# The edge pass of a graph layer: source logits added by TensorE in the turn of the logits, and the leaky step made on turned logits by VectorE and ScalarE together

## The chip, the cores and the metric

The kernel runs on one NeuronCore of one Trainium2 chip. The metric is device time of one execution in microseconds; the median of three runs stands for a kernel. The engines named below are TensorE (PE; its weight loads are PEld), VectorE (DVE), ScalarE (ACT), GpSimd (POOL, which issues the gathers here) and SyncE (SP, which issues the other transfers).

## The reference, cut to what matters

A graph attention layer and a linear attention are added to 6250 node rows of 256, then a mixture of experts follows. The change lies in the graph attention over 100,000 edges, sorted by target:

```
alpha = einsum(h_src, a_src) + einsum(h_dst, a_dst)          # one logit per edge and head, 8 heads
enc   = relu(edge_attr @ edge_W.T + edge_b)
alpha = alpha + sum(enc * h_dst)
alpha = where(alpha >= 0, alpha, 0.2 * alpha)                # the leaky step
amax  = segment_max(alpha, dst)
ex    = exp(alpha - amax[dst])
denom = segment_sum(ex, dst)
out   = segment_sum(h_src * ex / denom, dst)
```

## The kernel before, in words

`edge_pass` walks the edges in 55 batches (`NBATCH`) of 8 windows of 256 edges, that is 16 visits (`VB`) of 128 edges each. Five instruction streams, one for each engine, are written out by hand; they meet through semaphores, and each engine takes its own stream strictly in order. 48 of the batches lie in a loop of 4 turns with 12 batches written out in each (`TURNS`, `LONG`); the others stand before and behind it. In one batch `n` every stream goes through four quarters, `q` = 0 to 3, and works on up to three generations of data at once:

- of batch `n` (new): PE makes the edge encodings (`encode`) and fetches the target rows with one-hot matmuls (`fetch`); ACT takes the encodings out of PSUM (`encoded`); DVE multiplies the two (`multiply`, twice a quarter) and sums over 33 columns a head (`reduce`, once a quarter), which gives `alpha` with the edges on the partitions;
- of batch `n-1` (met): the logits get the part of the source rows (`add_sources`) and the leaky step (`leak`), PE turns them into PSUM with (visit, head) on the partitions and the edges along the free axis (`turn_logits`, tile `ps_alpha`, a part of the bank `ps_misc`), and DVE runs two maximum scans over them (`scans`), joins what neighbouring visits say (`across_visits`), and subtracts the maximum (`shifted`); ACT makes the exponentials, PE turns them back (`turn_back`);
- of batch `n-2` (old): DVE weighs the gathered source rows (`weigh`), PE collects them by target (`collect`) and joins them with the sums so far (`join`), DVE and ACT put them back into the sums `k.acc`, a part of `arena` (`accumulate` on DVE, `store` on ACT), and DVE fades the first tile's older sums (`fade_first`).

The order around the change, by engine and quarter:

- DVE, q = 0: `weigh`, `accumulate`, two `multiply`, `add_sources(n-1)`, `fade_first(n-2)`, `leak(n-1)`, `reduce`. q = 1: `weigh`, `accumulate`, `one_hot`, two `multiply`, `scans(n-1)`, `reduce`. q = 2 has `across_visits`, q = 3 `first_rows`.
- `fade_first` waits for `stored`, that is for ACT's `store(n-3, 3)` of the same quarter; that one waits for PE's `join(n-3, 3)`, which stands behind both `fetch` of the quarter in PE's stream.
- PE, q = 0: `encode` and `fetch` twice, `meet_fades`, `join`, two `collect`. q = 1: `encode` and `fetch` twice, `turn_logits(n-1)`, `join`, two `collect`. The first `join` of a quarter waits for the `accumulate` of DVE just before it; at the end of q = 3 stands `turn_back`.
- ACT, q = 0: `encoded`, `sources(n+1)`, two `distances`, `encoded`, two `distances`, `store`, `hot_rows`. `sources` copies the row numbers of batch `n+1` for the gather. q = 1 is the same without `sources`.
- POOL: `gather(n)` issues 16 indirect transfers, one a visit, into one of three buffers `rows`. It waits for the row numbers (`idx_ready`), and for each four visits until the batch three earlier has been weighed.

Each row of `rows` has 264 columns of features and behind them 8 source logits, one a head (`ROW:RG`). At the start of the pass the gathers of three batches can run ahead.

Of the kernel before, what the change touches and what calls it, by code (L numbers as in the profile page):

```python
# [25 lines left out]
P = 128  # L26
# [620 lines left out]
def edge_pass(nc, k):  # L647


    with ExitStack() as ctx:  # L650
# [14 lines left out]
        onehot_f = sb("onehot_f", [P, 8, P])  # L665
        fwd = sb("fwd", [P, P])
# [25 lines left out]
        logits_step, logits_ready, turned, best_step, ends_ready, ends_met = (  # L692
            sem("logits_step"), sem("logits_ready"), sem("logits_turned"), sem("best_step"), sem("ends_ready"), sem("ends_met"))
# [73 lines left out]
        def _(act):  # L767
# [5 lines left out]
            act.sem_inc(logits_ready, 3)  # L773
# [18 lines left out]

            def sources(n, s):
                act.wait_ge(logits_ready, n + 1)
                nc.scalar.copy(src_idx[s][:, :], k.src_col[:, bass.ds(n * VB, VB)]).then_inc(idx_ready, 1)
# [25 lines left out]
            def batch(n, j, new, met, old, ahead):  # L821
                older = not (isinstance(n, int) and n < 3)
                for q in range(4):
# [40 lines left out]
            batch(1, 1, True, True, False, False)  # L864
            batch(2, 2, True, True, True, True)
            with act.Fori(0, TURNS) as it:
                for j in range(LONG):
                    batch(it * LONG + (3 + j), j % 3, True, True, True, True)
            for n in range(TAIL, NBATCH):
                batch(n, n % 3, True, True, True, n < NBATCH - 1)  # L870
            batch(NBATCH, NBATCH % 3, False, True, True, False)
            batch(NBATCH + 1, (NBATCH + 1) % 3, False, False, True, False)
# [4 lines left out]
        def _(pe):  # L877
# [110 lines left out]
        def _(dve):  # L988
# [1209 lines left out]
```

## Time and profile before

| what | us |
|---|---|
| median of 3 runs | 2570.81 (2569.75 to 2572.03) |
| the profiled execution's own time | 2573.8 |
| its span, first to last instruction | 2572.0 |
| DVE busy in the span | 1749.0 (68%) |
| PE busy in the span | 2190.1 (85%) |
| ACT busy in the span | 1259.5 (49%) |
| POOL busy in the span | 1252.2 (49%) |

The profiled execution took 2573.8 us, 3.0 us above the median of the runs; 1.8 us of it lie outside the span. The edge pass reaches from about 366 us to 1576 us of the span, the gate and the experts take the rest. Shares over the whole span mix stages with different limits, so the edge pass is read from stretches of its own. In the timeline a row gives start, length, engine, line, operation, tiles, and in brackets the idle time before it with what ended it. Two DVE instructions in a row start up to 0.08 us before the end of the one before where the second need not wait for the first, so the cost of an instruction in a full stream is the distance of two starts, not its length.

### The profile page before, as it was taken

How to read it: one execution, taken by the hardware profiler on the slowest of the kernel's cores; microseconds unless marked ns; L12 is line 12 of the kernel's file. 1: busy time of each engine (PE TensorE's matmuls, PEld its weight loads, DVE VectorE, ACT ScalarE, POOL GpSimd, SP SyncE). 2: the span in 40 equal slices, each digit the busy share in tenths (PEclk: the TensorE clock that was granted, in tenths of full speed). 3: DMA queues.
4: the chain of work that ended last, by engine and by line, in shares of the span. 5: the costliest groups of instructions: out<-in, count | busy, mean ns of one | idle time of the engine just before them, and what ended most of it. 6: DMA issues, size and time to landing. Idle time of an engine off the chain costs nothing. (4 is left out here: it accounts for less than half of the span.)

```text
span 2572.0 us, 56690 instructions
## 1 busy us (share of the span) xinstructions
PE 2190.1 (85%) x13054; PEld 1716.7 (67%) x13055; DVE 1749.0 (68%) x3755; ACT 1259.5 (49%) x3297; POOL 1252.2 (49%) x1412
## 2 busy tenths in 40 slices
PE   0397767999899989998898997888999999999994
PEld 0265445666566656666666664477899898989983
DVE  4688968999899989998998997662333333333331
ACT  0165635666566656665666664532333333333331
POOL 3022027777777767776776751053334333333331
PEclk9998889999999999999999998898999999999997
DMA  8234057777777767776778764742222222222224
GB/s 213 72 142 130 3 167 236 225 226 225 213 221 223 221 197 218 223 221 197 216 225 236 219 180 133 225 159 57 37 33 35 35 34 37 33 36 34 36 35 114
DMA packets 236048, 367.82 MB, mean 143 GB/s; under 512 B 48176, under 2 KB 183868, under 8 KB 235514
## 3 DMA queue, kind: packets, MB, share of 16 engines
q0 software_dynamic: 63232, 155.47, 25.5%
q1 hardware_dynamic: 164797, 200.65, 25.3%
q10 hardware_dynamic: 7788, 9.19, 1.2%
q8 instruction: 75, 1.23, 0.2%
q14 instruction: 156, 1.27, 0.2%
HBM read 316.04 MB, written 61.97 MB: 147 GB/s over the span
## 5 line engine op out<-in xcount | busy, mean ns | idle before, releaser
L757 POOL DMA_INDIRECT rows<-h_rows,row_idx x880 | 837.6, 952 | 320.2 <-issue 290.9
L913 PE MATMUL ps_sum<-weighted,onehot_f 128*128 128x264 f32 x1760 | 446.4, 397 | 0.1
L1962 PE MATMUL e_ps_ht<-e_rows_t,w_now 128*128 128x128 f32 x3360 | 401.8, 278 | 0.0
L1962 PEld LDWEIGHTS e_ps_ht<-e_rows_t,w_now 128*128 128x128 f32 x3360 | 386.9, 193 | 5.6
L1926 POOL DMA_INDIRECT node_out<-e_out,node_row x105 | 178.4, 1699 | 435.4 <-ACT e_out L2006 317.8
L898 PE MATMUL ps_hd<-hd,onehot 128*128 128x264 bf16 x2640 | 377.5, 280 | 10.7 <-DMA hd<-hd_part_rows 4.2
L913 PEld LDWEIGHTS ps_sum<-weighted,onehot_f 128*128 128x128 f32 x1760 | 319.4, 192 | 91.0 <-ACT arena L819 42.4
L1972 PE MATMUL e_ps_y<-arena,hidden_t 128*128 x1680 | 379.9, 379 | 0.0
L782 ACT ACTIVATE enc<-ps_enc 128x512 f32<-128x512 f32 x440 | 262.2, 596 | 213.3 <-PE ps_enc L885 209.3
L1972 PEld LDWEIGHTS e_ps_y<-arena,hidden_t 128*128 128x128 f32 x1680 | 311.0, 190 | 39.3
L1002 DVE TENSOR_TENSOR prod<-enc,ps_hd 128x528 f32<-128x528 f32 x440 | 289.3, 696 | 21.5 <-PE ps_hd L898 19.7
L790 ACT ACTIVATE away<-iota_row,local_col 128x128 f32<-128x128 f32 x880 | 300.1, 392 | 0.5 <-issue 0.2
L898 PEld LDWEIGHTS ps_hd<-hd,onehot 128*128 128x128 bf16 x2640 | 258.1, 99 | 60.2 <-issue 13.9
L1015 DVE TENSOR_TENSOR weighted<-rows,ps_misc 128x1056 f32<-128x1056 f32 x220 | 274.2, 1247 | 28.7 <-PE ps_misc L938 15.2
L1007 DVE TENSOR_REDUCE alpha<-prod 128x32 f32<-128x1056 f32 x220 | 273.7, 1244 | 0.1
L2069 DVE TENSOR_SCALAR hidden_t<-e_ps_ht,b_cols 128x128 f32<-128x128 f32 x420 | 118.2, 344 | 224.1 <-PE e_ps_ht L1962 224.1
L2006 ACT ACTIVATE e_out<-e_ps_y,row_weight 128x256 f32<-128x256 f32 x105 | 49.8, 474 | 399.5 <-PE e_ps_y L1972 399.5
L919 PE MATMUL ps_sum<-arena,ident 128*128 x440 | 157.0, 439 | 74.9 <-DVE arena L1026 61.7
L885 PE MATMUL ps_enc<-enc_w,ea_t 128*128 128x256 bf16 x880 | 173.2, 279 | 33.2 <-issue 16.7
L819 ACT COPY arena<-ps_sum 128x264 f32 x220 | 83.4, 379 | 226.5 <-PE ps_sum L919 226.5
L2052 DVE TENSOR_SCALAR e_rows<-e_rows 128x256 f32<-128x256 f32 x106 | 43.7, 412 | 189.2 <-DMA e_rows<-x_rows,from_row_now 189.2
L2074 DVE COPY w_now<-w_t 128x1024 f32 x106 | 74.2, 700 | 130.0 <-issue 129.9
(373 smaller groups left out, 2829.0 us busy)
## 6 DMA issues: line engine op xcount, KB each, us to landing
hd<-hd_part_rows SPq DMA_DIRECT2D x440, 198.0 KB
loc_row<-local_rows SPq DMA_DIRECT2D x110, 256.0 KB, 4.3
w_raw<-in_W SPq DMA_DIRECT2D x16, 1024.0 KB, 5.5
rows<-h_rows,row_idx POOLq DMA_INDIRECT x880
hd_part_rows<-h_parts SPq DMA_DIRECT2D x49, 198.0 KB, 2.0
h_rows<-h_row SPq DMA_DIRECT2D x49, 136.0 KB, 1.7
base_rows<-base_ring SPq DMA_DIRECT2D x49, 128.0 KB, 1.7
g_base<-base_rows SPq DMA_DIRECT2D x7, 896.0 KB
```

The costliest lines, as they stand in the source:

```text
L757: pool.indirect_dma_start(rows[s][:, v, :], None, k.h_rows[:, :], bass.IndirectOffsetOnAxis(ap=src_idx[s][:, v:v + 1], axis=0)).then_inc(r ...
L782: nc.scalar.activation(enc[:, p % 2].rearrange("p v (h d) -> p v h d", d=HW)[:, :, :, 0:D], ps_enc[:, :, :].rearrange("p v (h d) -> p v h ...
L790: nc.scalar.activation(away[:, v, :], k.iota_row[:, :], ACT.Abs, scale=-1.0, bias=k.local_col[:, bass.ds(n * VB + (4 * q + v), 1)]).then_i ...
L885: last = nc.tensor.matmul(ps_enc[:, v, :], ea_t[half][:, c:c + P], k.enc_w[:, :], start=True, stop=True)
L898: last = nc.tensor.matmul(ps_hd[:, 2 * (p % 2) + v, 0:ROW], onehot[half][:, c:c + P], hd[p % 4][:, i * ROW:(i + 1) * ROW], start=i == 0, s ...
L913: last = nc.tensor.matmul(ps_sum[p % 2][:, 0:ROW], onehot_f[:, b, :], weighted[:, b, :], start=v == 0, stop=v == 1 and p % 2 == 0)
L1002: nc.vector.tensor_tensor(prod[:, b:b + 2, :], enc[:, p % 2], ps_hd[:, 2 * (p % 2):2 * (p % 2) + 2, 0:ROW], ALU.mult).then_inc(prod_done, 1)
L1007: nc.vector.tensor_reduce(alpha[:, s, 4 * q:4 * q + 4, :].rearrange("p v h -> p (v h)"), heads(prod[:, b:b + 4, :].rearrange("p v c -> p ( ...
L1015: nc.vector.tensor_tensor(weighted[:, b:b + 4, :].rearrange("p v (h d) -> p v h d", d=HW), rows[s][:, 4 * q:4 * q + 4, 0:ROW].rearrange("p ...
L1926: pool.indirect_dma_start(k.node_out[:, :], bass.IndirectOffsetOnAxis(ap=node_row[s][:, 0:1], axis=0), out[s][:, :], None, compute_op=ALU. ...
L1962: last = nc.tensor.matmul(ps_ht[n][:, m * P:(m + 1) * P], w1[s][:, 2 * a + n, m * P:(m + 1) * P], rows_t[s][:, a * P:(a + 1) * P], start=a ...
L1972: last = nc.tensor.matmul(ps_y[s][:, 0:C], hidden_t[s][:, m, :], k.w2_t[:, bass.ds(e * 4 + m // 2, 1), (m % 2) * C:(m % 2 + 1) * C], start ...
```

## The change

`add_sources` and `leak` are gone from DVE. In their place:

- ACT copies the 8 source logits of each edge out of the gathered rows into a dense tile `own` (`own_logits`, q = 0, before the second pair of `distances`), once the gathers have landed;
- PE's turn is now two fp32 matmuls into the same PSUM tile, `alpha` against the identity and then `own` against the identity, the second adding to the first;
- ACT makes a fifth of the turned logits (`fifths`, q = 1, before the second pair of `distances`) into `fifth`;
- DVE takes the maximum of the turned logits and their fifth into `leaky` (`leak`, q = 1, just before the scans), and the first scan and the subtraction read `leaky` in SBUF in place of `ps_alpha` in PSUM;
- `sources(n+1)` goes from q = 0 to q = 1 in ACT's stream, and loses its wait.

```
@@ edge_pass, scalar
+            def own_logits(m, s, turn):
+                act.wait_ge(rows_in[s], turn * (16 * VB) + 16 * VB)
+                act.wait_ge(turned, m)
+                nc.scalar.copy(own[:, :, :], rows[s][:, :, ROW:RG]).then_inc(own_ready, 1)
+
+            def fifths(m):
+                act.wait_ge(turned, m + 1)
+                act.wait_ge(leaky_ready, m)
+                nc.scalar.activation(fifth[:, :], ps_alpha[:, :], ACT.Copy, scale=0.2).then_inc(fifth_ready, 1)
+
             def sources(n, s):
-                act.wait_ge(logits_ready, n + 1)
                 nc.scalar.copy(src_idx[s][:, :], k.src_col[:, bass.ds(n * VB, VB)]).then_inc(idx_ready, 1)
...
-                        if ahead and q == 0 and pair == 0:
+                        if met and q == 0 and pair == 1:
+                            own_logits(n - 1, (j + 2) % 3, turn if j > 0 else turn - 1)
+                        if ahead and q == 1 and pair == 0:
                             sources(n + 1, (j + 1) % 3)
+                        if met and q == 1 and pair == 1:
+                            fifths(n - 1)
@@ edge_pass, tensor
             def turn_logits(m, s):
-                pe.wait_ge(logits_ready, m + 4)
-                pe.wait_ge(shifted_ready, m + 3)
+                pe.wait_ge(reduced, m * 4 + 6)
+                pe.wait_ge(leaky_ready, m)
                 pe.wait_ge(weighted_ready, m * 4 + 10)
-                nc.tensor.transpose(ps_alpha[:, :], alpha[:, s].rearrange("p v h -> p (v h)"), k.ident[:, :]).then_inc(turned, 1)
+                nc.tensor.matmul(ps_alpha[:, :], alpha[:, s].rearrange("p v h -> p (v h)"), k.ident[:, :], start=True, stop=False)
+                pe.wait_ge(own_ready, m + 1)
+                nc.tensor.matmul(ps_alpha[:, :], own[:, :, :].rearrange("p v h -> p (v h)"), k.ident[:, :], start=False, stop=True).then_inc(turned, 1)
@@ edge_pass, vector
-            def add_sources(m, s, turn):
-                dve.wait_ge(rows_in[s], turn * (16 * VB) + 16 * VB)
-                dve.wait_ge(reduced, m * 4 + 6)
-                nc.vector.tensor_tensor(alpha[:, s], alpha[:, s], rows[s][:, :, ROW:RG], ALU.add).then_inc(logits_step, 1)
-
-            def leak(m, s):
-                dve.wait_ge(logits_step, m + 1)
-                nc.vector.scalar_tensor_tensor(alpha[:, s], alpha[:, s], 0.2, alpha[:, s], ALU.mult, ALU.max).then_inc(logits_ready, 1)
+            def leak(m):
+                dve.wait_ge(fifth_ready, m + 1)
+                nc.vector.tensor_tensor(leaky[:, :], ps_alpha[:, :], fifth[:, :], ALU.max).then_inc(leaky_ready, 1)
...
-                nc.vector.tensor_tensor_scan(fwd[:, :], reset[:, 0:P], ps_alpha[:, :], FAR, ALU.add, ALU.max).then_inc(best_step, 1)
+                nc.vector.tensor_tensor_scan(fwd[:, :], reset[:, 0:P], leaky[:, :], FAR, ALU.add, ALU.max).then_inc(best_step, 1)
...
-                nc.vector.tensor_tensor(shifted[:, :], ps_alpha[:, :], best[:, :], ALU.subtract).then_inc(shifted_ready, 1)
+                nc.vector.tensor_tensor(shifted[:, :], leaky[:, :], best[:, :], ALU.subtract).then_inc(shifted_ready, 1)
...
-                    if met and q == 0:
-                        add_sources(n - 1, s1, turn if j > 0 else turn - 1)
                     if q == 0 and old:
                         fade_first(n - 2, tiles[0])
                         first = tiles
-                    if met and q == 0:
-                        leak(n - 1, s1)
                     if met and q == 1:
+                        leak(n - 1)
                         scans(n - 1, s1, turn if j > 0 else turn - 1)
```

DVE's stream at the end of q = 0, first before and then of the changed kernel (`prod` is written by `multiply`, `arena` by `fade_first`, L1039 is `add_sources`, L1043 the old `leak`, L1007 and L1025 `reduce`; REGISTER_ALU and ISA are register work of the sequencer):

```order
L1002 TENSOR_TENSOR prod<-enc,ps_hd 128x528
L1038 REGISTER_ALU
L1039 TENSOR_TENSOR alpha<-alpha,rows2 128x128
L1033 REGISTER_ALU
L1033 ISA
L1033 SCALAR_TENSOR_TENSOR arena<-ps_misc,not_first,arena 128x264
L1043 SCALAR_TENSOR_TENSOR alpha<-alpha 128x128
L1005 REGISTER_ALU
L1007 TENSOR_REDUCE alpha<-prod 128x32
```

```order
L1020 TENSOR_TENSOR prod<-enc,ps_hd 128x528
L1051 REGISTER_ALU
L1051 ISA
L1051 SCALAR_TENSOR_TENSOR arena<-ps_misc,not_first,arena 128x264
L1023 REGISTER_ALU
L1025 TENSOR_REDUCE alpha<-prod 128x32
L1033 TENSOR_TENSOR weighted<-rows1,ps_misc 128x1056
L1044 TENSOR_TENSOR arena<-arena,ps_sum0 128x264
L1011 TENSOR_SCALAR onehot1<-loc_row1,iota_col 128x1024
L1016 REGISTER_ALU
L1017 REGISTER_ALU
L1020 TENSOR_TENSOR prod<-enc,ps_hd 128x528
```

Two instructions of 128 columns, one ahead of `fade_first` and one behind it, have left q = 0; in q = 1, behind the second `prod`, there is now the row `L1056 TENSOR_TENSOR leaky<-ps_misc,fifth 128x128` ahead of the scan.

ACT's stream in q = 0 from the first `encoded` on, before and changed (`enc` is `encoded`, `row_idx` is `sources`, `away` is `distances`, `arena` is `store`):

```order
L782 ACTIVATE enc<-ps_enc 128x16x32
L795 ISA
L795 COPY row_idx1<-src_col 128x16
L789 REGISTER_ALU
L790 ISA
L790 ACTIVATE away<-iota_row,local_col 128x128
L790 ISA
L790 ACTIVATE away<-iota_row,local_col 128x128
L780 REGISTER_ALU
L782 ACTIVATE enc<-ps_enc 128x16x32
L790 ISA
L790 ACTIVATE away<-iota_row,local_col 128x128
```

```order
L785 ACTIVATE enc<-ps_enc 128x16x32
L792 REGISTER_ALU
L793 ISA
L793 ACTIVATE away<-iota_row,local_col 128x128
L793 ISA
L793 ACTIVATE away<-iota_row,local_col 128x128
L783 REGISTER_ALU
L785 ACTIVATE enc<-ps_enc 128x16x32
L799 COPY own_logits<-rows1 128x128
L793 ISA
L793 ACTIVATE away<-iota_row,local_col 128x128
L793 ISA
```

The copy of the source logits now stands ahead of the last two `away`, behind which the `store` of the quarter follows in both; the copy of the row numbers has gone a quarter back.

## Rows read from the trace of the kernel before

**Rows 1.** The page, part 2: the span in 40 equal slices, busy tenths.
```profile
DVE  4688968999899989998998997662333333333331
```
**Rows 2.** The waits, 500 to 1400 us: waiter <- releaser: us in total, times, longest.
```profile
DVE arena L1033 <- ACT arena L819: 25.8, 41, 1.2
```
**Rows 3.** The timeline of DVE, 1009 to 1034 us: start, length, instruction [idle before].
```profile
1011.84 0.28 DVE L1039 TENSOR_TENSOR alpha<-alpha,rows 128x128 f32<-128x128 f32 x1
1012.71 0.49 DVE L1033 SCALAR_TENSOR_TENSOR arena<-ps_misc,not_first,arena 128x264 f32 x1 [0.59 <-ACT arena L819]
1013.12 0.28 DVE L1043 SCALAR_TENSOR_TENSOR alpha<-alpha 128x128 f32<-128x128 f32 x1
1013.32 1.25 DVE L1007 TENSOR_REDUCE alpha<-prod 128x32 f32<-128x1056 f32 x1
...
1015.64 0.42 DVE L1026 TENSOR_TENSOR arena<-arena,ps_sum 128x264 f32 x1
...
1016.43 1.30 DVE L1002 TENSOR_TENSOR prod<-enc,ps_hd 128x528 f32<-128x528 f32 x2
1017.66 0.41 DVE L1049 TENSOR_TENSOR_SCAN fwd<-visit_masks,ps_misc 128x128 f32<-128x128 bf16 x1
1018.10 0.42 DVE L1051 TENSOR_TENSOR_SCAN best<-visit_masks,fwd 128x128 f32<-128x128 bf16 x1
...
1026.37 0.42 DVE L1026 TENSOR_TENSOR arena<-arena,ps_sum 128x264 f32 x1
...
1033.70 0.49 DVE L1033 SCALAR_TENSOR_TENSOR arena<-ps_misc,not_first,arena 128x264 f32 x1 [0.59 <-ACT arena L819]
```
**Rows 4.** The timeline of PE, 1005 to 1022 us.
```profile
1006.23 0.71 PE L919 MATMUL ps_sum<-arena,ident 128*128 x2 [0.89 <-DVE arena L1026]
...
1011.03 0.71 PE L919 MATMUL ps_sum<-arena,ident 128*128 x2
...
1015.78 0.33 PE L926 MATMUL ps_misc<-ident,alpha 128*128 128x128 f32 x1 [0.23 <-DVE weighted L1015]
1016.40 0.71 PE L919 MATMUL ps_sum<-arena,ident 128*128 x2 [0.29 <-DVE arena L1026]
...
1021.12 0.41 PE L931 MATMUL ps_misc<-visit_ends,same_h 128*128 128x32 f32 x2 [0.20 <-DVE weighted L1015]
```
**Rows 5.** The timeline of PE, 2003 to 2007 us, in the experts.
```profile
2003.41 3.74 PE L1962 MATMUL e_ps_ht<-e_rows_t,w_now 128*128 128x128 f32 x32
```
**Rows 6.** The timeline of ACT, 1009 to 1018 us.
```profile
1009.81 0.20 ACT L795 COPY row_idx<-src_col 128x16 uint32 x1
...
1010.98 0.69 ACT L790 ACTIVATE away<-iota_row,local_col 128x128 f32<-128x128 f32 x2
1011.99 0.38 ACT L819 COPY arena<-ps_sum 128x264 f32 x1 [0.33 <-PE ps_sum L919]
...
1017.36 0.38 ACT L819 COPY arena<-ps_sum 128x264 f32 x1 [1.27 <-PE ps_sum L919]
```
**Rows 7.** Groups by line and form, 500 to 1400 us, DVE: busy us, mean ns.
```profile
L1049 DVE TENSOR_TENSOR_SCAN fwd<-visit_masks,ps_misc 128x128 f32<-128x128 bf16 x42 | 17.2, 410 | 0.0
...
L1067 DVE TENSOR_TENSOR shifted_sb<-ps_misc,best 128x128 f32<-128x128 f32 x42 | 12.2, 291 | 1.6
L1039 DVE TENSOR_TENSOR alpha<-alpha,rows 128x128 f32<-128x128 f32 x41 | 11.7, 284 | 0.0
```
**Rows 8.** Groups by line and form, 500 to 1400 us, ACT.
```profile
L806 ACT ACTIVATE ex_t<-shifted_sb 128x128 f32<-128x128 f32 x42 | 12.6, 301 | 0.0
```
**Rows 9.** The timeline of POOL, 960 to 1130 us.
```profile
985.38 0.95 POOL L757 DMA_INDIRECT rows<-h_rows,row_idx  x1 [0.72 <-issue]
...
1011.38 0.95 POOL L757 DMA_INDIRECT rows<-h_rows,row_idx  x1 [0.30 <-issue]
```
**Rows 10.** The timeline of DVE, 325 to 440 us, the start of the pass.
```profile
411.40 0.29 DVE L1039 TENSOR_TENSOR alpha<-alpha,rows 128x128 f32<-128x128 f32 x1 [3.17 <-DMA rows<-h_rows,row_idx]
```
**Rows 11.** The timeline of DVE, 1535 to 1600 us, the first batch without new edges.
```profile
1550.80 0.42 DVE L1049 TENSOR_TENSOR_SCAN fwd<-visit_masks,ps_misc 128x128 f32<-128x128 bf16 x1
```

More of the change, by code:

```diff
@@ L665, in edge_pass @@
         onehot_f = sb("onehot_f", [P, 8, P])
+        own = sb("own_logits", [P, VB, H])
+        leaky = sb("leaky", [P, P])
+        fifth = sb("fifth", [P, P])
         fwd = sb("fwd", [P, P])
@@ L691, in edge_pass @@
         onehot_ready, prod_done, reduced = sem("onehot_ready"), sem("prod_done"), sem("reduced")
-        logits_step, logits_ready, turned, best_step, ends_ready, ends_met = (
-            sem("logits_step"), sem("logits_ready"), sem("logits_turned"), sem("best_step"), sem("ends_ready"), sem("ends_met"))
+        own_ready, leaky_ready, turned, best_step, ends_ready, ends_met = (
+            sem("own_logits_ready"), sem("leaky_ready"), sem("logits_turned"), sem("best_step"), sem("ends_ready"), sem("ends_met"))
+        fifth_ready = sem("fifth_ready")
         shifted_ready, rise_ready, exp_ready, fade_ready, ex_turned = (
@@ L772, in _ @@
             act.sem_inc(shifted_ready, 3)
-            act.sem_inc(logits_ready, 3)
             act.sem_inc(faded, 1)
@@ L819, in store, with batch @@
                 nc.scalar.copy(k.acc[:, bass.ds(tile, 1), :].rearrange("p a c -> p (a c)"), ps_sum[1][:, 0:ROW]).then_inc(stored, 1)
-            def batch(n, j, new, met, old, ahead):
+            def batch(n, j, turn, new, met, old, ahead):
                 older = not (isinstance(n, int) and n < 3)
@@ L863, in _ @@
             last.then_inc(added, 1)
-            batch(1, 1, True, True, False, False)
-            batch(2, 2, True, True, True, True)
+            batch(1, 1, 0, True, True, False, False)
+            batch(2, 2, 0, True, True, True, True)
             with act.Fori(0, TURNS) as it:
                 for j in range(LONG):
-                    batch(it * LONG + (3 + j), j % 3, True, True, True, True)
+                    batch(it * LONG + (3 + j), j % 3, it * (LONG // 3) + (1 + j // 3), True, True, True, True)
             for n in range(TAIL, NBATCH):
-                batch(n, n % 3, True, True, True, n < NBATCH - 1)
-            batch(NBATCH, NBATCH % 3, False, True, True, False)
-            batch(NBATCH + 1, (NBATCH + 1) % 3, False, False, True, False)
+                batch(n, n % 3, n // 3, True, True, True, n < NBATCH - 1)
+            batch(NBATCH, NBATCH % 3, NBATCH // 3, False, True, True, False)
+            batch(NBATCH + 1, (NBATCH + 1) % 3, (NBATCH + 1) // 3, False, False, True, False)
             last = node_tiles(act, k, NBATCH - 1, 1)
@@ L1034, in fade_first @@
                                                ALU.add, ALU.mult).then_inc(faded, 1)
-            def add_sources(m, s, turn):
-                dve.wait_ge(rows_in[s], turn * (16 * VB) + 16 * VB)
-                dve.wait_ge(reduced, m * 4 + 6)
-                nc.vector.tensor_tensor(alpha[:, s], alpha[:, s], rows[s][:, :, ROW:RG], ALU.add).then_inc(logits_step, 1)
-            def leak(m, s):
-                dve.wait_ge(logits_step, m + 1)
-                nc.vector.scalar_tensor_tensor(alpha[:, s], alpha[:, s], 0.2, alpha[:, s], ALU.mult, ALU.max).then_inc(logits_ready, 1)
+            def leak(m):
+                dve.wait_ge(fifth_ready, m + 1)
+                nc.vector.tensor_tensor(leaky[:, :], ps_alpha[:, :], fifth[:, :], ALU.max).then_inc(leaky_ready, 1)
             def scans(m, s, turn):
-                dve.wait_ge(turned, m + 1)
+                dve.wait_ge(leaky_ready, m + 1)
                 dve.wait_ge(masks_in[s], turn * 16 + 16)
                 reset = masks[s][:, 2 * P:3 * P + 1]
-                nc.vector.tensor_tensor_scan(fwd[:, :], reset[:, 0:P], ps_alpha[:, :], FAR, ALU.add, ALU.max).then_inc(best_step, 1)
+                nc.vector.tensor_tensor_scan(fwd[:, :], reset[:, 0:P], leaky[:, :], FAR, ALU.add, ALU.max).then_inc(best_step, 1)
                 dve.wait_ge(best_step, m * 6 + 1)
```

## The prediction, made before the changed kernel ran

> **What bounds the kernel now.** First the page's slices: DVE is busy in nine tenths or more of almost every slice of the edge pass [rows 1], so an instruction taken from DVE looks like time won. The waits say where DVE isn't the limit: in 900 us it stood 25.8 us, 41 times, at `fade_first` for ACT's `store` [rows 2], that is 0.63 us in every batch. So the timeline of one batch comes next. Its period is 1033.70 - 1012.71 = 20.99 us from one `fade_first` to the next [rows 3]; most of the others are 20.9. The batch has two parts. From `fade_first` at 1012.71 to the end of the last `accumulate` at 1026.37 + 0.42 = 1026.79, 14.08 us, DVE stands nowhere. From there to the next `fade_first`, 6.91 us, PE sets the pace: its `join` of q = 3 waits for that `accumulate` ([rows 4], 1006.23, one batch earlier), and from there its stream runs through to the `join` of q = 0 at 1011.03, which shows no wait. That ends at 1011.74, ACT's `store` starts 0.25 us later [rows 6], ends at 1012.37, and `fade_first` starts 0.34 us after that. DVE comes early to this meeting and idles 0.59 us [rows 3]. What is saved on DVE in the first part counts; what is saved in the second part, where `add_sources` stands, only makes the idle longer.
>
> **The change part by part, for one batch.**
>
> `add_sources` goes. It starts at 1011.84, ends at 1012.12, and behind it DVE idles until 1012.71 [rows 3]. PE and ACT, which set 1012.71, don't wait for it. Gain: 0; the idle before `fade_first` grows to about 0.87. What it hid behind was PE's chain, and that stays.
>
> The old `leak` goes. It stands behind `fade_first`, in the first part. By starts it takes 1013.32 - 1013.12 = 0.20 us [rows 3]. Gain: 0.20.
>
> The new `leak` comes, ahead of the first scan, also in the first part. Its form (128 columns, PSUM and SBUF in, SBUF out) is that of the subtraction `shifted_sb`, 0.291 us [rows 7]. The scan must wait for its result: between the first and the second scan, which wait in the same way, lie 18.10 - 17.66 - 0.41 = 0.03 us [rows 3]. Before, the scan could start 0.07 us ahead of the end of `multiply` (1016.43 + 1.30 = 1017.73 against 1017.66); now `leak` has that place, and the scan starts 0.29 + 0.03 = 0.32 us behind it. Cost: 0.32.
>
> The scan and the subtraction read SBUF in place of PSUM. The trace has no scan of this kind from SBUF without a reversed step. Bounds: `shifted_sb` 0.291 (PSUM) against `add_sources` 0.284 (SBUF) gives -0.01 for each [rows 7]; the second scan, from SBUF, takes 0.42 against 0.41 [rows 3], which gives +0.01; as a lower end, no instruction of 128 columns here goes under 0.28, which would give the scan -0.13. I take -0.01 in all, by the nearest pair.
>
> So the first part grows by 0.32 - 0.20 - 0.01 = 0.11 us.
>
> PE's turn grows. One pass of 0.33 us [rows 4] becomes two fp32 matmuls, and an fp32 matmul shows as two records (x2 at L931, 0.41 us for 32 columns). Of 128 columns 32 records take 3.74 us, 0.11 each [rows 5]. The turn then lasts about 0.33 + 3 x 0.11 = 0.66 us. It may start 0.15 earlier than 1015.78, since `weigh` of q = 1 ends 0.20 earlier and PE's fetch is done by 1015.55 (0.23 idle before the turn). It ends at about 1016.3. The next `join` waits for `accumulate`, now ending at 1015.86; the 0.34 us of hand-over put it at 1016.20, and PE idled 0.29 ahead of it before [rows 4]. Late by 0.1 at most, and PE idles 0.20 again before the next quarter's L931: nothing on the path.
>
> ACT's fifth. It starts at about 1016.4; nearest row `ex_t`, also 128 columns, 0.30 us [rows 8]. With a hand-over of up to 0.34 us DVE may start `leak` at 1017.05. DVE comes there at 1017.66 - 0.20 = 1017.46. The wait is hidden by 0.4 us. Behind it on ACT are two `distances` and a `store` that before started after 1.27 us of idle [rows 6]; 0.69 us of `distances` end at 1017.4, the `store` was at 1017.36. Late by 0.1 at most, and PE's second `collect` that waits for it again has the idle before L931 in reserve.
>
> ACT's `own_logits`. It stands ahead of the last `distances` before the `store` on which `fade_first` waits: here a delay would count in full. Length 0.30 as `ex_t`, about 0.20 by starts. `distances` ended at 1010.98 + 0.69 = 1011.67, ACT then idled 0.33 us until the `store` at 1011.99 [rows 6], which is set by the `join`. Adding 0.20, less up to 0.09 for `sources` that has left, leaves 0.1 to 0.2 us of idle. Cost 0, and 0.1 if the strided copy is slow. Its wait for the gathers: POOL issues 16 at a step of 0.95 + 0.30 = 1.25 us [rows 9], 20.0 us a batch, and the rows asked for from 1011.4 on are read two batches later. No cost.
>
> `sources` comes up to a quarter of a batch later, at most 5.2 us. POOL needs 20.0 of 20.9 us and spends the rest in short waits (0.72 in place of 0.30) [rows 9]; it would start each set later and wait there instead. The rows land more than 10 us ahead of need. Hidden by that.
>
> The ends of the pass. At the start DVE waited 3.17 us for the gathers in batch 2 [rows 10]; now ACT waits, and DVE can go on with `fade_first`, `reduce` and `weigh`. This could give up to 2 us, but the next 16 gathers land 20.0 us later, at 411.4 + 20.0 = 431.4, just when ACT wants them, so I take -0.6. Batch 1, where DVE had no such idle, saves the 0.3 of `add_sources`. In the first batch without new edges the scan followed the turn at once [rows 11]: turn +0.33, fifth with hand-overs +0.45, new `leak` +0.32, old one -0.20, of which some slack takes part: +0.7. Together -0.2.
>
> **Sum.** 53 periods lie between the first full batch and the last: 53 x 0.11 - 0.2 = 5.6 us. The profiled execution of 2573.8 us would become 2579.4; from the median, 2570.8 + 5.6 = 2576.4 us, 0.22% more.
>
> **A rule against the rows.** For a VectorE instruction of 128 columns the rows show 0.007 us between a PSUM and an SBUF source [rows 7]. The Trainium skill (VectorE: DVE Perf Modes, The TRN2 errata) puts the fixed part at 120 cycles from PSUM and 58 from SBUF, 0.065 us apart. By that rule the scan and the subtraction would save 0.13 us, the first part would grow by nothing, and the kernel would stay at about 2570.7. By the rows it grows. That is the second rival.
>
> **The rivals.**
> 1. *Faster: DVE's own work sets `fade_first`.* If it started when DVE is ready, the 0.28 of `add_sources` would come back too: 0.11 - 0.28 = -0.17 a batch, 53 x 0.17 = 9.0 us less, 2561.6 us. For it: DVE's nine tenths [rows 1]. Against it: 0.59 us of idle before each `fade_first` [rows 3], so that all of it would have to come from something that the trace hides. It decides once PE and ACT are 0.59 us earlier.
> 2. *No change: reading SBUF makes the scan shorter.* If the scan falls to the 0.28 of the shortest 128-column instruction, -0.13, the first part grows by 0.32 - 0.20 - 0.13 = -0.01, and the time is 2570.8 - 0.5 - 0.2 = 2570.1 us. Half of it gives 2573. Against it: the second scan, from SBUF, is no shorter.
> 3. *Slower still: the `store` comes late.* If `own_logits` takes more than the 0.33 us of idle on ACT (0.09 more with `sources` gone), each 0.1 us over moves `fade_first` by 0.1: 53 x 0.1 = 5.3 us, 2581.7 us. For it: ACT's stream is strict, and the copy reads 16 pieces of 8 columns. Against it: no ACT instruction of 128 columns in the pass is longer than 0.39 us by its length (`distances`, 0.69 for two) [rows 6].
> 4. *Slower: the fifth comes late.* From 0.4 us of delay on, DVE stands at `leak` with its scans, `reduce` and the next `weigh` behind it; 0.1 beyond costs 5.3 us: 2581.7 too.
>
> **How the numbers follow.** The forecast with 0.09 to 0.13 a batch (4.6 to 6.7 us, 2575.4 to 2577.5) has 66%; the first rival 7%, the second with all between it and the forecast 11%, the third 11%, the fourth 5%. A measurement of this kernel can tell about 0.2% from no change, 5.1 us, so 2575.9 cuts the forecast: 40 of its 66 lie above, 26 below. Slower 40 + 11 + 5 = 56%, same 26 + 11 = 37%, faster 7%. The range leaves out the first rival, the lower part of the second and the upper part of the third: 2571.5 to 2581.5.
>
> **What would show it.** Right: the idle before `fade_first` near 0.87 us and still ended by ACT's `arena`; the row of `leaky` at 0.29 us with no idle before it, and the scan 0.32 behind its start; the period 20.9 + 0.11; the `store` of q = 0 still 0.25 behind the end of the `join`; POOL's idle gathered before the first of 16. Wrong: a shorter idle before `fade_first` with a shorter period (rival 1), a scan well under 0.41 (rival 2), a `store` of q = 0 with no idle before it (rival 3), or DVE idle before `leaky` ended by ACT (rival 4).

## The result, and the profile after

| | before | changed |
|---|---|---|
| median of 4 runs, us | 2570.28 (2569.65 to 2572.03) | 2588.57 (2585.59 to 2590.33) |
| ratio | | 1.0066, 95% interval 1.0053 to 1.0079 |
| the profiled execution, us | 2573.8 | 2589.3 |
| its span, us | 2572.0 | 2587.5 |

The changed kernel is slower by 18.3 us, 0.7%. The forecast was 5.6 us: the side was right, the size was not, and the time lies 7 us above the upper end of the range. The profiled execution of before lay 3.5 us above its median, that of the changed kernel 0.7, so the two traces differ by 15.5 us only.

The waits of the changed kernel, 500 to 1400 us (waiter <- releaser: us in total, times, longest), answer to [rows 2]:

```profile
DVE arena L1051 <- ACT arena L831: 32.7, 41, 1.4
ACT fifth L804 <- PE ps_misc L944: 30.1, 42, 0.7
ACT enc L785 <- issue: 17.8, 8, 7.5
```

`fade_first` (now L1051) still waits for ACT's `store` in every batch, and longer: 32.7 / 41 = 0.80 us in place of 0.63 (0.87 was forecast). The third row is new and comes up again below; before, the same wait was 0.5 us in all of the pass. Now VectorE's timeline, two batches one behind the other (start, length, instruction, [idle before]), for [rows 3]:

```profile
1020.49 0.49 DVE L1051 SCALAR_TENSOR_TENSOR arena<-ps_misc,not_first,arena 128x264 f32 x1 [0.79 <-ACT arena L831]
1020.90 1.24 DVE L1025 TENSOR_REDUCE alpha<-prod 128x32 f32<-128x1056 f32 x1
...
1023.96 1.31 DVE L1020 TENSOR_TENSOR prod<-enc,ps_hd 128x528 f32<-128x528 f32 x2
1025.19 0.28 DVE L1056 TENSOR_TENSOR leaky<-ps_misc,fifth 128x128 f32<-128x128 f32 x1
1025.50 0.42 DVE L1062 TENSOR_TENSOR_SCAN fwd<-visit_masks,leaky 128x128 f32<-128x128 bf16 x1
...
1041.48 0.49 DVE L1051 SCALAR_TENSOR_TENSOR arena<-ps_misc,not_first,arena 128x264 f32 x1 [0.79 <-ACT arena L831]
...
1046.18 0.28 DVE L1056 TENSOR_TENSOR leaky<-ps_misc,fifth 128x128 f32<-128x128 f32 x1
1046.60 0.42 DVE L1062 TENSOR_TENSOR_SCAN fwd<-visit_masks,leaky 128x128 f32<-128x128 bf16 x1
1047.06 0.42 DVE L1064 TENSOR_TENSOR_SCAN best<-visit_masks,fwd 128x128 f32<-128x128 bf16 x1
...
1062.61 0.49 DVE L1051 SCALAR_TENSOR_TENSOR arena<-ps_misc,not_first,arena 128x264 f32 x1 [0.83 <-ACT arena L831]
```

The first period is 20.99 us, the second 21.13. In the first the scan starts 1025.50 - 1025.19 = 0.31 us behind `leaky`, as forecast; in the second 0.42. TensorE's turn and the `join` behind it, for [rows 4], and ScalarE around `own_logits` and the fifth, for [rows 6]:

```profile
1023.36 0.49 PE L942 MATMUL ps_misc<-ident,alpha 128*128 128x128 f32 x2
1023.68 0.39 PE L944 MATMUL ps_misc<-ident,own_logits 128*128 128x128 f32 x2
1023.98 0.71 PE L935 MATMUL ps_sum<-arena,ident 128*128 x2
```
```profile
1018.67 0.29 ACT L799 COPY own_logits<-rows 128x128 f32<-128x128 f32 x1
1018.86 0.69 ACT L793 ACTIVATE away<-iota_row,local_col 128x128 f32<-128x128 f32 x2
1019.77 0.38 ACT L831 COPY arena<-ps_sum 128x264 f32 x1 [0.21 <-PE ps_sum L935]
...
1024.11 0.28 ACT L804 ACTIVATE fifth<-ps_misc 128x128 f32<-128x128 f32 x1 [0.72 <-PE ps_misc L944]
```

The groups by form of the changed kernel, 500 to 1400 us (busy us, mean ns), for [rows 7]:

```profile
L1062 DVE TENSOR_TENSOR_SCAN fwd<-visit_masks,leaky 128x128 f32<-128x128 bf16 x42 | 17.8, 425 | 3.3
L1080 DVE TENSOR_TENSOR shifted_sb<-leaky,best 128x128 f32<-128x128 f32 x42 | 12.3, 292 | 1.4
L1056 DVE TENSOR_TENSOR leaky<-ps_misc,fifth 128x128 f32<-128x128 f32 x42 | 11.8, 282 | 0.0
```

**Where the time went.** The pass is cut at the starts of its 55 `fade_first`. "Ordinary" is the mean of the 46 periods that hold neither a turn of the loop nor an end of the pass; "long" are the 4 periods with the three turns of the loops and the place where SyncE leaves its loop, counted above the ordinary one. The first experiment below measures the changed kernel a second time and stands beside it. All in us:

| | before | changed | changed again |
|---|---|---|---|
| start of the second `fade_first` | 433.6 | 434.1 | 432.2 |
| ordinary period | 20.922 | 21.111 | 21.127 |
| the three turns of the loop, above it, sum | 22.0 | 23.8 | 24.3 |
| the place where SyncE leaves its loop, above it | 5.0 | 5.8 | 6.9 |
| from the second `fade_first` to the last | 1130.4 | 1144.2 | 1146.6 |
| behind the last one | 1008.0 | 1009.3 | 1007.7 |

So 53 x 0.19 to 0.205 = 10 to 11 us lie in the ordinary work, 1.8 to 2.3 at the turns of the loop, 0.8 to 1.9 where SyncE leaves its loop, and about 1 in the last period. The third of these can't be put down to the change: over all the kernels of this study that place costs 5.0 to 6.8 us with the ScalarE stream of before and 4.6 to 6.9 with the new one. An ordinary period is cut in two where the prediction cut it, at the `accumulate` of q = 3 (by its start): the first part grew from 13.65 to 13.82 and 13.83 us in the two traces, the second from 7.27 to 7.30. What lies behind the pass varies from 1003.9 to 1009.3 over the kernels of this study, with nothing changed there.

### The profile page after: what moved, and what is told of

The parts are those of the page before. It is cut to its first block and busy times, and to the rows that moved or that the text cites. A ratio compares the mean times of both kernels' runs of the same rounds, so it can differ in the third digit from the quotient of the medians.

```text
span 2587.5 us, 57125 instructions
## 1 busy us (share of the span) xinstructions
PE 2206.0 (85%) x13219; PEld 1737.8 (67%) x13220; DVE 1743.6 (67%) x3700; ACT 1284.0 (50%) x3407; POOL 1255.6 (49%) x1412
## 5 line engine op out<-in xcount | busy, mean ns | idle before, releaser
L1025 DVE TENSOR_REDUCE alpha<-prod 128x32 f32<-128x1056 f32 x220 | 273.8, 1244 | 0.2
```

The costliest lines, as they stand in the source:

```text
L1025: nc.vector.tensor_reduce(alpha[:, s, 4 * q:4 * q + 4, :].rearrange("p v h -> p (v h)"), heads(prod[:, b:b + 4, :].rearrange("p v c -> p ( ...
```

## The experiments

**1. The changed kernel again.** No edit.

> The changed kernel once more, as a control on the chip of the next three. If the 18 us are the kernel's own, the ratio to before is again 1.0066 (1.0053 to 1.0079); if chip or moment made part of them, it falls towards the 1.0022 of the prediction.

2588.78 us, ratio 1.0067 (1.0050 to 1.0084). The difference is real; beside 16 runs of the kernel before (median 2572.03) it is 16.8 us. The table above has its trace.

**2. Is what `add_sources` occupies free?** The kernel before, without the addition (its logits lack the source part; the two waits of `add_sources` stay):

```
-                nc.vector.tensor_tensor(alpha[:, s], alpha[:, s], rows[s][:, :, ROW:RG], ALU.add).then_inc(logits_step, 1)
...
-                dve.wait_ge(logits_step, m + 1)
```

> The kernel before without the addition of the source logits (left out altogether; its waits stay). Theory (PE and ACT set the start of fade_first, 0.63 us of idle lie before it): 0 us, the idle grows to 0.9 us, ratio 1.000. Rival (DVE's own work sets it): 53 x 0.28 = 15 us less, ratio 0.994.

2572.75 us, ratio 1.0003 (0.9994 to 1.0013), ordinary period 20.924. Its wait at `fade_first`, 500 to 1400 us:

```profile
DVE arena L1033 <- ACT arena L819: 35.1, 41, 1.4
```

35.1 in place of 25.8 us: 0.23 a batch of the 0.28 has become idle. The main gain that the change could have had is worth nothing where it stands. Rival 1 falls.

**3. The same instruction on the other side of the meeting.** `leak` ahead of `fade_first`:

```
+                    if met and q == 0:
+                        leak(n - 1, s1)
                     if q == 0 and old:
                         fade_first(n - 2, tiles[0])
                         first = tiles
-                    if met and q == 0:
-                        leak(n - 1, s1)
```

> The kernel before with the old leaky step ahead of fade_first, in DVE's idle time, and nothing else moved. Theory: 0.20 us a batch leave the part that DVE sets, 53 x 0.20 = 10.6 us less, 2559.7 us, ratio 0.9959; the idle before fade_first falls from 0.63 to 0.32. Rival (the place of an instruction on DVE doesn't matter, its sum does): no change.

2562.31 us, ratio 0.9966 (0.9954 to 0.9977); ordinary period 20.735, 0.187 less. In its waits (500 to 1400 us) ACT has nearly gone from `fade_first`, but an idle time that no engine ended has come:

```profile
DVE arena L1033 <- issue: 7.7, 30, 0.3
DVE arena L1033 <- ACT arena L819: 5.0, 12, 0.9
```

**4. Fill the whole idle time.** In addition `reduce` of q = 0 ahead of `fade_first`:

```
+                    if new and q == 0:
+                        reduce(n, q, s)
                     if q == 0 and old:
                         fade_first(n - 2, tiles[0])
```

> The kernel before with leaky step and the reduce of q = 0 both ahead of fade_first, so that its idle is filled and fade_first comes late instead. Theory: the batch becomes DVE's own work, 20.92 - 0.63 = 20.3 us, 53 x 0.63 = 33 us less, about 2537 us, ratio 0.987. POOL needs 20.0 us a batch and would not bind. Rival (PE's chain from the last accumulate to the store sets the batch whatever stands before fade_first, and what is behind moves up against another wait): no more than the 10.6 us of the run with the leaky step alone.

2540.83 us, ratio 0.9883 (0.9867 to 0.9900); ordinary period 20.351, 0.571 less. One batch in its timeline:

```profile
1014.64 0.28 DVE L1039 TENSOR_TENSOR alpha<-alpha,rows 128x128 f32<-128x128 f32 x1
1014.96 0.29 DVE L1043 SCALAR_TENSOR_TENSOR alpha<-alpha 128x128 f32<-128x128 f32 x1
1015.17 1.25 DVE L1007 TENSOR_REDUCE alpha<-prod 128x32 f32<-128x1056 f32 x1
1016.33 0.48 DVE L1033 SCALAR_TENSOR_TENSOR arena<-ps_misc,not_first,arena 128x264 f32 x1
```

`fade_first` has no idle before it. Experiments 2 to 4 show the two parts of the batch: an instruction ahead of the meeting is free, the same one behind it costs its full 0.2 us, and the 0.6 us of idle can be had by moving what is there, with nothing made faster.

**5. The 0.11 us of some batches.** The wait for the masks goes ahead of `leaky`:

```
@@ def scans(m, s, turn):
-                dve.wait_ge(masks_in[s], turn * 16 + 16)
@@ def batch
+                        dve.wait_ge(masks_in[s1], (turn if j > 0 else turn - 1) * 16 + 16)
                         leak(n - 1)
```

> The changed kernel with one line moved: VectorE's wait for the masks stands ahead of leaky instead of between leaky and the first scan. In the changed kernel the gap between the end of leaky and the start of the scan is 0.035 us in two batches of three and 0.142 us in the third, where a register instruction with the wait on it lies between the two. Theory (the register instruction costs the 0.107): moved ahead of leaky it is taken while the multiply still runs, the gap is 0.035 in every batch, the period falls by 0.036 on average and the kernel by 53 x 0.036 = 1.9 us, to about 2586.7. Rival (the third buffer's masks or the fifth come late): the gap only moves ahead of leaky, nothing changes, 2588.6.

2584.63 us, ratio 1.0045 (1.0028 to 1.0062); ordinary period 21.075 in place of 21.111, just the 0.036. In the changed kernel the line between `leaky` and scan (L1060, queried by its line) shows

```profile
L1060 DVEq EVENT_SEMAPHORE  x35: 21/21/21, 395.0 to 1565.0; - x35
L1060 DVEq FUSED_REGOPS  x20: 57/57/64, 439.1 to 1440.3; - x20
```

a register operation of 57 ns in 20 of 55 batches, and 20 scans started 0.14 us behind `leaky`, the other 35 after 0.034. With the wait moved up, all 55 start after 0.034, as in this row pair of its timeline:

```profile
564.63 0.28 DVE L1056 TENSOR_TENSOR leaky<-ps_misc,fifth 128x128 f32<-128x128 f32 x1
564.95 0.42 DVE L1061 TENSOR_TENSOR_SCAN fwd<-visit_masks,leaky 128x128 f32<-128x128 bf16 x1
```

In the kernel before the same register operation is there in as many batches,

```profile
L1047 DVEq FUSED_REGOPS  x20: 53/53/53, 437.1 to 1426.5; - x20
```

but no instruction had to be waited for between the `multiply` of 0.70 us and the scan, so it ran under the work ahead (at 437.06, 1.46 us before the scan). The median fell by 3.9 us, of which the ordinary periods give 53 x 0.036 = 1.9. The intervals of the two ratios overlap, so the medians alone would not show the gain; the 20 gaps that are gone do.

**6. Cover the scan's wait with work.** `reduce` of q = 1 between `leaky` and the scan:

```
                     if met and q == 1:
                         leak(n - 1)
+                    if new and q == 1:
+                        reduce(n, q, s)
+                    if met and q == 1:
                         scans(n - 1, s1, turn if j > 0 else turn - 1)
```

> The changed kernel with the reduce of q = 1 put between leaky and the first scan instead of behind the visit ends. Theory (leaky costs more than its length because the scan has to wait for it: 0.081 of gap in place of the 0.08 by which two independent instructions overlap): now leaky, reduce and scan overlap, the scan's wait is hidden, and the period falls by 0.081 + 0.08 = 0.16, less 0.02 that may stay: 53 x 0.14 = 7.4 us, 2581 us. Rival 1 (the fifth or the turn set the scans, VectorE would wait anyway): no change, 2588.6. Rival 2 (the visit ends come 1.16 us later to TensorE and its matmul for them holds up the join behind it): slower, up to 53 x 0.5 = 26 us.

2599.13 us, ratio 1.0102 (1.0085 to 1.0119): 10 us slower, ordinary period 21.327. A miss, and by none of the three ways expected:

```profile
1097.22 0.28 DVE L1056 TENSOR_TENSOR leaky<-ps_misc,fifth 128x128 f32<-128x128 f32 x1
1097.42 1.24 DVE L1025 TENSOR_REDUCE alpha<-prod 128x32 f32<-128x1056 f32 x1
1098.58 0.41 DVE L1062 TENSOR_TENSOR_SCAN fwd<-visit_masks,leaky 128x128 f32<-128x128 bf16 x1
...
1099.48 0.19 DVE L1066 TENSOR_TENSOR visit_ends<-of_visit,best 128x32 f32<-128x32 f32 x1
1099.94 1.25 DVE L1033 TENSOR_TENSOR weighted<-rows,ps_misc 128x1056 f32<-128x1056 f32 x1 [0.26 <-issue]
```

From `leaky` to the scan the gain is there (no idle, and a scan of 0.41): on the mean of the ordinary batches 0.17 us from the start of `leaky` to the start of the second scan, without the `reduce` between. But `weighted` waits 0.26 us for nothing that an engine does. Ahead of it in the stream `node_tiles` loads the number of the tiles into a register (L116, queried by its line, VectorE):

```profile
L116 DVEq TENSOR_LOAD <-nt_words x165: 299/304/550, 405.4 to 1600.0; - x165
```

In this batch the load starts at 1099.59, once `visit_ends` is under way, and ends at 1099.89; `weighted` starts 0.05 later. In the changed kernel the same load starts 0.11 us behind the start of `visit_ends` too, but there the `reduce` of 1.24 us covers it. From the start of `visit_ends` to the next instruction it is now 0.46 us on the mean, where it was 0.11, so 0.35 are lost there against the 0.17 won; the last 0.04 of the 0.22 by which the period grew were not traced to one place. That is the mechanism of experiment 5 at a larger size. It is also that of the `issue` row of experiment 3: with `leak` of 0.29 us ahead of it, two register operations of `fade_first` itself end at 1007.73, 0.20 us behind the end of `leak`, and it starts at 1007.79.

**7. ScalarE's part alone**, in the kernel before, called at the places that they have in the changed one, with `sources` at q = 1:

```
+            def own_logits(m, s, turn):
+                act.wait_ge(rows_in[s], turn * (16 * VB) + 16 * VB)
+                act.wait_ge(turned, m)
+                nc.scalar.copy(own[:, :, :], rows[s][:, :, ROW:RG]).then_inc(own_ready, 1)
+
+            def fifths(m):
+                act.wait_ge(turned, m + 1)
+                nc.scalar.activation(fifth[:, :], k.ident[:, :], ACT.Copy, scale=0.2)
```

> The kernel before with ScalarE's part of the change alone: the copy of the source logits in its place with its waits, one more copy of 128 columns (of the identity, in place of the turned logits) in the place of the fifth and behind the same wait for the turn, and the row numbers for the gathers at q = 1. What the two copies write is read by nobody; VectorE and TensorE are those of before. Theory A (ScalarE's part is hidden in the ordinary batch, and at the turns of the loop the longer code of ScalarE comes late): ordinary period +0.00, the four long periods +3.4 us or up to +5 together, kernel 2574 to 2575. Theory B (the long periods grow because of VectorE's or TensorE's own work): all periods as before, 2570.3. Theory C (ScalarE's two copies are what delays the store and so fade_first): ordinary period +0.1 or more, 2576 and above.

2577.18 us, ratio 1.0022 (1.0012 to 1.0032), 5 us more. The kernel holds two things beside ScalarE's copies: TensorE waits for `own_ready` behind its transpose (`pe.wait_ge(own_ready, m + 1)`), though the expectation calls its stream that of before, and ScalarE's loop works out the turn number that the wait for the gathers needs. The profiled execution is the fastest of the ten, 2573.0 us, 4.1 of which come from behind the pass (1003.9 against 1008.0). Its pass, from the second `fade_first` to the last, is 5.2 us longer: 2.5 in the ordinary periods, 2.4 in the long ones (29.4 in place of 27.0), 0.3 in the ends.

The ordinary period is 20.969, 0.047 longer and not 0.00, of which 0.038 (by starts) lie in a longer `one_hot` (mean 0.523 in place of 0.487 at q = 1; in the changed kernel it is 0.482). So about 2 of the 5 us belong to this kernel alone. The median lies in the range given for theory C, but the period doesn't; theory A has the place right and the time not. The row that points at the place is the wait without a releaser ahead of `encoded`, here from 430 to 1560 us, of before, of the changed kernel, and of this experiment:

```profile
ACT enc L782 <- issue: 0.5, 1, 0.5
```
```profile
ACT enc L785 <- issue: 17.8, 8, 7.5
```
```profile
ACT enc L785 <- issue: 17.1, 5, 8.2
```

Rows of the first turn, before and then changed:

```profile
687.13 0.60 ACT L782 ACTIVATE enc<-ps_enc 128x512 f32<-128x512 f32 x1 [6.79 <-PE ps_enc L885]
```
```profile
691.50 0.60 ACT L785 ACTIVATE enc<-ps_enc 128x512 f32<-128x512 f32 x1 [7.49 <-issue]
692.13 0.70 DVE L1020 TENSOR_TENSOR prod<-enc,ps_hd 128x528 f32<-128x528 f32 x1 [2.28 <-ACT enc L785]
```

What ScalarE does in this wait is seen from its register operations, branches and loads (queried by their lines). In every trace it pauses behind the branch that ends the turn (L866 before, L882 in the changed kernel). With the new stream it pauses a second time a few instructions on: in the changed kernel between the register load of `node_tiles` (L116) and a register operation of `encoded` (L783), in this experiment one instruction later. With the stream of before `encoded` starts 0.64 us behind the start of TensorE's encodings, so ScalarE waits for TensorE; the last column is what it starts later than that. The three turns, in us:

| | pause behind the branch | second pause | `encoded` later by |
|---|---|---|---|
| before | 5.3, 4.7, 3.9 | 0.04, 0.04, 0.04 | 0, 0, 0 |
| changed | 5.1, 4.1, 5.0 | 2.0, 2.3, 2.0 | 1.1, 0.4, 1.0 |
| changed again | 4.7, 5.2, 4.1 | 1.9, 2.0, 2.3 | 0, 1.3, 1.7 |
| this experiment | 5.1, 4.4, 6.0 | 1.9, 2.0, 1.9 | 1.2, 0, 1.3 |

The 16 turns in all traces with the ScalarE stream of before have no second pause above 0.04 us, and the 17 in all traces with the new one have one of 1.9 to 2.6. At seven of the nine turns in the last three rows `encoded` starts late for it, by 2.5, 3.0 and 2.5 us in all. This accounts for what the new stream costs at the turns: over the five traces that have it with 12 batches in a turn, the three turns cost 23.8 to 26.2 us above the ordinary period, and 21.0 to 21.6 without that lateness; in the four of before and of experiments 2, 3 and 8 it is 21.7 to 22.5 (in experiment 4, where much more has been moved, 19.7). In the changed kernel the second pause stands ahead of a register operation that waits for no engine, and in every kernel it stands at the same instruction in every turn, so it is a matter of how much code there is or where it lies. Which of the two, and whether code is being fetched in it, no run here shows.

**8. TensorE's part alone**, in the kernel before:

```
-                nc.tensor.transpose(ps_alpha[:, :], ...).then_inc(turned, 1)
+                nc.tensor.matmul(ps_alpha[:, :], ..., k.ident[:, :], start=True, stop=True)
+                nc.tensor.matmul(ps_alpha[:, :], ..., k.ident[:, :], start=True, stop=True).then_inc(turned, 1)
```

> The kernel before with TensorE's part of the change alone: the turn of the logits as two fp32 matmuls against the identity in place of one transpose, the second writing the same values again. ScalarE and VectorE are those of before. In the changed kernel the turn's two matmuls reach from 3.08 to 3.58 us behind the start of fade_first, 0.17 more than the 0.33 of before. Theory (hidden: the join behind them waits for VectorE anyway): ordinary period 20.92 as before, kernel 2570 to 2572. Rival (the join and all behind it come later): 53 x 0.17 = 9 us more, 2580.

2572.90 us, ratio 1.0008 (0.9998 to 1.0017), ordinary period 20.931 against 20.922: 0.01 a batch. The turn lasts 0.71 us there in place of 0.33, and is hidden all the same.

**9. Fewer turns of the loop.** Three kernels: the changed one with 2 turns of 24 batches, and that of experiment 4 with 2 turns of 24 and with 1 of 48. The edit is one line each (48 in the third):

```
-LONG = 12
+LONG = 24
```

> The changed kernel with the same 48 batches in 2 turns of a loop of 24 in place of 4 turns of 12. The batches on which a turn of the loop falls are long ones: 29.2, 29.2 and 28.8 us in the changed kernel against 21.1 (28.0, 28.3 and 28.5 against 20.9 in the one before), and a fourth long one, 26.9, lies where SyncE leaves its loop. Theory (each turn of the loop costs some 8 us of instruction supply, whatever its length): the first and the third of them become ordinary ones, 8.1 + 7.7 = 15.8 us less, 2572.8 us. Rival (the cost goes with the amount of code, so that the one turn that is left takes twice as long): 2580 to 2588.6.

> The kernel before with the source logits' addition, the leaky step and the reduce of q = 0 all ahead of fade_first, and the 48 batches in 2 turns of 24. The same with 4 turns of 12 took 2540.8 us, and its first and third turn cost 6.3 and 6.6 us above its ordinary period of 20.35. Theory (those two turns go and nothing else changes): 2540.8 - 12.9 = 2527.9 us. Rival (twice as long code costs as much in the turn that is left): 2535 to 2541.

> As the run before, with one turn of 48 batches, so that no batch has a turn of the loop behind it. Theory (three turns of 6.3, 6.8 and 6.6 us go): 2540.8 - 19.7 = 2521.1 us. Rival (the straight code is fetched too slowly and stalls elsewhere): no faster than the version with two turns.

| | us | ratio | long periods above the ordinary one |
|---|---|---|---|
| changed, 24 | 2569.98 | 0.9992 (0.9981 to 1.0003) | 0.2, 8.1, 0.2, 6.1 |
| experiment 4, 24 | 2525.13 | 0.9820 (0.9803 to 0.9836) | -0.1, 8.1, -0.1, 5.5 |
| experiment 4, 48 | 2520.30 | 0.9798 (0.9781 to 0.9814) | 0.0, 0.0, 0.0, 6.8 |

The theories said 2572.8, 2527.9 and 2521.1 us. A batch with a turn behind it becomes an ordinary one, and the turn that stays costs 8.1 us and not twice what it did (8.0 in the changed kernel, 6.8 in that of experiment 4): the rivals fall. TensorE's stall at the one turn left in the changed kernel:

```profile
942.35 0.61 PE L901 MATMUL ps_enc<-enc_w,ea_t 128*128 128x256 bf16 x2 [5.33 <-issue]
```

With 48 batches no such row is left at `encode`. One wait without a releaser stays, at `fetch` in the fourth long period, where the wait of the other traces is ended by the transfers of `hd` that SyncE issues:

```profile
PE ps_hd L898 <- issue: 5.5, 1, 5.5
```

The Trainium skill (Runtime: NRT & Kernel Launch, Instruction fetch mechanics) says that code is fetched ahead in sequence only, and that a taken branch outside the pages held has to wait for a fetch; by that rule a turn costs the same however many batches it holds. The runs agree in the main: 8.1 us with 24 batches, 6.3 to 9.7 with 12. The section gives no size for the stall.

**10. Both at once in the changed kernel**: the masks' wait of experiment 5, the `reduce` of q = 0 of experiment 4, two turns of 24.

> The changed kernel with the masks' wait ahead of leaky, the reduce of q = 0 ahead of fade_first, and 2 turns of 24. VectorE stands 0.81 us in every batch ahead of fade_first in the changed kernel, and the reduce takes 1.16 us by starts. Theory A (VectorE then sets the period, as in the kernel before with the same reordering, and its work per batch is the same in both: 0.48 us of addition and leaky step before, 0.46 us of new leaky step, hand-over and longer scan after): the period falls by 0.74 to 0.80 to about 20.33, 53 x 0.77 = 41 us, and with 16 us for two turns less and 1.9 for the masks' wait 2588.6 - 59 = 2530 us, within 4 us of the same reordering of the kernel before. Theory B (taking the addition from VectorE does help once VectorE is the bound): 0.28 us more a batch, 15 us below it, about 2513 us.

2528.08 us, ratio 0.9827 (0.9810 to 0.9844). The ordinary period is 20.335 us, against 20.361 and 20.334 for the two with `add_sources` and the old `leak`; in none of the three is there more than 0.01 us of idle before `fade_first` on the mean. Where VectorE sets the pace, both ways to compute the logits take it the same time. Theory B falls. The fastest kernel of the study is the one before with `add_sources`, `leak` and `reduce` of q = 0 ahead of `fade_first` and 48 batches in one piece, 2520.30 us, 2% less than before.

## Why the prediction was off

**Right, by its steps.** The place of the two parts of the batch and of the meeting (experiments 2 to 4). `add_sources` worth nothing, and the idle before `fade_first` grown, still ended by ACT. The old `leak` worth 0.19 to 0.20. `leaky` 0.282 us by its length (0.291 forecast), with no idle before it. The fifth 0.278 us long and ready 0.8 us ahead of need. The turn 0.71 us long (0.66 forecast) and hidden. The `store` of q = 0 still set by the `join`, with 0.24 us of idle on the mean. The gathers: the second wait of the start, now ScalarE's, ended at 432.57 us where 431.4 was worked out. The last period, +1.04 where +0.7 was expected.

**Wrong, first: the first part of the batch grew by 0.17 to 0.18, not by 0.11.** Two terms of the sum fail. The hand-over from `leaky` to the scan was taken from the row pair of the two scans, 0.03 us. It is that in 35 batches, but 0.142 in 20 (0.073 on average), because a register operation stands between the two that was covered before (experiment 5): 0.04 a batch. And the scan from SBUF was put at 0.01 less, where it takes 0.425 us against 0.410 from PSUM [rows 7]: with what follows it 0.02 to 0.03 a batch. The nearer row was the second scan, also from SBUF, whose 0.42 was used as a mere bound. The memory isn't the cause: in experiment 6 the 54 scans that don't wait for the instruction just ahead take 0.411 us with the same tile in SBUF, and the one that does, in the batch without new edges, 0.423. So both terms are one thing, the scan that now has to wait for `leaky`. Together they are 0.06 to 0.07 of the 0.08 that a batch was short. The rest is in the second part, which was to stay as it was and grew by 0.02; why is open. Over 53 periods the 0.08 are 4.2 us in the first trace of the changed kernel, 5.0 (0.095 a batch) in the second.

**Wrong, second: ScalarE's two copies were costed at 0 because their rows in an ordinary batch had idle time beside them.** They do. But the sum had 53 equal periods, and four of the pass are 5 to 9 us longer. At the three turns of the loop ScalarE, with its new stream, pauses a second time, and `encoded` comes late for it (experiment 7): 2.5 and 3.0 us in the two traces of the changed kernel, 2.5 in the one with its part alone. Above the turns of the one trace of before that leaves 1.8 and 2.3 us, since their other part varies by a few tenths from trace to trace. The rest of the long periods, 0.8 and 1.9 us, lies where SyncE leaves its loop and is within what that place varies by. None of the rivals was about this place. The `issue` rows of the trace before showed these stalls, and the sum left them out.

**Third, the ends and the base.** The ends of the pass were put at -0.2 us. They are +1.6 in the first trace of the changed kernel (the start +0.4 where -0.9 was worked out, the rest +1.2 against +0.7) and -0.4 in the second. Behind the pass the two traces differ from that of before by +1.3 and -0.3, which is no work of the change. So the first trace is accounted for: 4.2 for the ordinary batches, 2.6 for the long ones (1.8 of them the turns), 1.8 for the ends and 1.3 behind them are 9.9 us, and 15.5 - 5.6 = 9.9 were missing. The last 2.8 lie in the base: the profiled execution of before was 3.5 us above its median and that of the changed kernel 0.7, so the medians are 18.3 us apart. Of the 12.7 us between forecast and measurement, 4.9 are therefore no cost of the change that these traces show: 0.8 where SyncE leaves its loop, 1.3 behind the pass and 2.8 in the base.

Rival 2 (a shorter scan) has the sign of its term against it. The subtraction takes 0.292 us from SBUF and 0.291 from PSUM [rows 7]. Of the Trainium skill's rule (VectorE: DVE Perf Modes, The TRN2 errata), 0.065 us between a PSUM and an SBUF source, this shows nothing. Rivals 3 and 4 didn't happen: in the ordinary batch ScalarE is idle 0.24 us before that `store` (0.18 at the least), and the fifth ends 0.80 us before `leaky` starts. Only at the two ends of the pass did `leaky` wait for the fifth, 0.14 us at 415 us and 1.33 us in the last period.

Open is why an ordinary batch of experiment 7 has a longer `one_hot`, and what makes ScalarE pause a second time at the turns. No kernel was run with one of its two copies alone, or with the same stream at another place in the code.

## What to carry to other kernels

Before an instruction is taken off the busiest engine, find the meeting it hurries to: with idle time ahead of the meeting it is free, and moving work from behind the meeting to its front gains what removing it doesn't. A new dependent step costs more than its length: the hand-over, the overlap that two independent instructions have, and the register work that a long neighbour used to cover. And write the sum over the periods as they are, the turns of the loop among them: an engine that waits for others in an ordinary batch can be the last one back at a turn, and sets it then.

## What the runs showed of the hardware

- A turn of the loop costs this pass 6.3 to 9.7 us with 12 batches in it and 8.1 with 24; three turns less gave 20.5 us (2540.83 to 2520.30), 19.4 of them in the periods of the two traces.
- ScalarE pauses 3.9 to 6.0 us behind the branch in all 33 turns of the traces. With 16 of them that is all; in the 17 with the new ScalarE stream a second pause of 1.9 to 2.6 us follows within a few instructions.
- Register work between two VectorE instructions ran unseen under instructions of 0.70 us (53 ns of it) and 1.24 us (a load of 304 ns), and showed behind short ones: 0.11 us for one operation of 57 ns behind `leaky` (0.28 us), 0.26 us for a register load of 304 ns behind `visit_ends` (0.19 us).
- The same maximum scan of 128 columns from SBUF takes 0.425 us when it waits for the instruction just ahead of it, and 0.411 when it doesn't (experiment 6); from PSUM and without that wait it takes 0.410.
